# Cross attention of layers 1 to 3: where the maximum and the result are turned

## What was changed

In layers 1 and 3 `place_top` moves from behind the low weighing to behind the high weighing, and `put_top` from behind the fourth exponential to behind the second; `turn_result` moves from ahead of the first score piece of the third unit to behind its low weighing, and `put_result` to the start of the fourth unit. In layer 2 only `place_top` moves: from ahead of the first two score pieces to behind the high weighing. No instruction is added or taken away.

```diff
--- before.py
+++ after.py
@@ -1693,18 +1693,15 @@
                             pe.wait_ge(top_placed, UNITS * b + u + 2)
                             weights(*after(b, u, q, 1), 0)
                             weights(*after(b, u, q, 1), 1)
-                        if u == 2 and not paired:
-                            pe.wait_ge(mixed_out, 2 * (b + 1))
-                            turn_result()
-                        if paired and ahead_2:
-                            if u == 3:
-                                pe.wait_ge(heads_out, b + 1)
-                            place_top(*after(b, u, q, 2)[:2])
                         if ahead_3:
                             scores(*after(b, u, q, 3), 0)
                             if paired:
                                 scores(*after(b, u, q, 3), 1)
                         weigh_high(b, u, q)
+                        if ahead_2:
+                            if u == 3:
+                                pe.wait_ge(heads_out, b + 1)
+                            place_top(*after(b, u, q, 2)[:2])
                         do_fill(2 * u)
                         if ahead:
                             weights(*after(b, u, q, 1), 2)
@@ -1713,14 +1710,10 @@
                         if ahead:
                             weights(*after(b, u, q, 1), 3)
                         weigh_low(b, u, q)
-                        if paired and u == 2:
+                        if u == 2:
                             pe.wait_ge(mixed_out, 2 * (b + 1))
                             pe.wait_ge(top_placed, UNITS * b + u + 3)
                             turn_result()
-                        if not paired and ahead_2:
-                            if u == 2:
-                                pe.wait_ge(heads_out, b + 1)
-                            place_top(*after(b, u, q, 2)[:2])
                         if ahead_3:
                             scores(*after(b, u, q, 3), 2)
                             if paired:
@@ -1815,14 +1808,12 @@
                             act.wait_ge(mixed_done, UNITS * b + u + 1)
                             exps(*after(b, u, q, 1)[:2], 0)
                             exps(*after(b, u, q, 1)[:2], 1)
-                        if paired and ahead_2:
+                        if ahead_2:
                             put_top(*after(b, u, q, 2))
                         do_fill(2 * u)
                         if ahead:
                             exps(*after(b, u, q, 1)[:2], 2)
                             exps(*after(b, u, q, 1)[:2], 3)
-                        if not paired and ahead_2:
-                            put_top(*after(b, u, q, 2))
                         keep_raw(b, u, q)
                         do_fill(2 * u + 1)
                         if prepare and split:
@@ -1953,7 +1944,7 @@
                     for u in range(UNITS):
                         ahead_3 = project or u + 3 < UNITS
                         following = after(b, u, q, 3)[:2]
-                        if paired and u == 3:
+                        if u == 3:
                             put_result(b)
                         if ahead_3:
                             find_top(*following, 0)
@@ -1963,8 +1954,6 @@
                             do_low(2 * u - 1)
                         if u == 1:
                             share_out(b, 1 - q)
-                        if not paired and u == 2:
-                            put_result(b)
                         if ahead_3 and not paired:
                             find_top(*following, 1)
                         do_low(2 * u)
```

## The program it belongs to

```python
q = _split_heads(query @ Wq.T + bq)          # 16 heads of 16
k = _split_heads(key @ Wk.T + bk)
v = _split_heads(value @ Wv.T + bv)
scores = jnp.einsum('bhqd,bhkd->bhqk', q, k) / jnp.sqrt(jnp.float32(D_K))
scores = jnp.where(m, scores, NEG_INF)       # layers 1 and 3 only
p_attn = jax.nn.softmax(scores, axis=-1)
p_attn = jnp.where(m, p_attn, 0.0)           # layer 1 only
x = jnp.einsum('bhqk,bhkd->bhqd', p_attn, v)
x = x.transpose(0, 2, 1, 3).reshape(B, S, D_MODEL)
return x @ Wo.T + bo
```

## Where the time went without the edit

| | |
|---|---|
| time, median of 3 runs | 5495.09 us (5494.82 to 5500.47) |
| time of the profiled execution | 5495.3 us |
| its span | 5493.5 us |
| TensorE matmul busy | 4670.9 us (85%) |
| VectorE busy | 3178.7 us (58%) |
| ScalarE busy | 2452.6 us (45%) |
| GpSimd busy | 2328.3 us (42%) |

### One profiled run, no edit

One profiled execution on the slowest core, in us unless ns is written; L12 is line 12 of the kernel. 1 busy time (PEld: TensorE's weight loads), 2 busy tenths in 40 slices (PEclk: granted clock), 3 DMA queues, 4 the chain that ended last, 5 costly groups with the idle time before them and its releaser, 6 DMA issues. The chain is left out here.

```text
span 5493.5 us, 110147 instructions
## 1 busy us (share of the span) xinstructions
PE 4670.9 (85%) x43448; PEld 3251.5 (59%) x43448; DVE 3178.7 (58%) x6656; ACT 2452.6 (45%) x5263; POOL 2328.3 (42%) x2354
## 2 busy tenths in 40 slices
PE   5787878795899997779978989759979999977898
PEld 3466666684566666646646666435545666667565
DVE  4667676345666664444456666556556666644444
ACT  1455545321566662144435566322225666521554
POOL 1466767300466661033316666323315666600332
PEclk9899999866999996689989999879989999966899
DMA  1433232001344330011033343111114333200110
GB/s 51 155 97 111 95 114 92 28 0 36 85 111 106 102 84 8 3 62 46 31 82 98 99 118 106 30 38 44 47 42 105 96 97 105 75 14 2 54 46 31
DMA packets 238295, 376.94 MB, mean 69 GB/s; under 512 B 87696, under 2 KB 154616, under 8 KB 237626
## 3 DMA queue, kind: packets, MB, share of 16 engines
q1 hardware_dynamic: 237888, 371.31, 23.6%
HBM read 208.73 MB, written 28.54 MB: 43 GB/s over the span
## 5 line engine op out<-in xcount | busy, mean ns | idle before, releaser
L1841 DVE TENSOR_REDUCE cross_top_parts<-cross_score_ps 128x1 f32<-128x512 f32 (+3 forms) x1536 | 845.4, 571 | 553.0 <-PE cross_score_ps L1565 550.6
L1541 POOL TENSOR_TENSOR cross_probs_low<-cross_probs 128x512 f16<-128x512 f32 (+1 forms) x768 | 656.7, 879 | 955.7 <-ACT cross_probs L1767 955.4
L1541 POOL TENSOR_TENSOR cross_probs_low<-x_norm_t 128x512 f16<-128x512 f32 (+1 forms) x768 | 658.2, 878 | 338.1 <-ACT x_norm_t L1767 337.6
L2203 PE MATMUL ffn_up_ps<-ffn_xnt_high,ffn_w_up_high 128*128 128x512 f16 x992 | 390.4, 394 | 149.5 <-POOL ffn_w_up_low L2160 83.6
L2306 DVE TENSOR_TENSOR ffn_hid_low<-ffn_hid_piece,ffn_hid_high 128x512 f16<-128x512 f32 (+1 forms) x384 | 385.0, 1009 | 198.8 <-ACT ffn_hid_piece L2258 99.3
L1580 PE MATMUL cross_weight_ps<-cross_q_parts,cross_k_rows 98*128 98x128 f16 (+3 forms) x4992 | 468.9, 225 | 34.6 <-issue 14.6
L1565 PE MATMUL cross_score_ps<-cross_k_rows,cross_q_parts 33*128 33x512 f16 (+3 forms) x1280 | 436.2, 347 | 24.9 <-DVE cross_top_parts L1841 16.4
L1580 PEld LDWEIGHTS cross_weight_ps<-cross_q_parts,cross_k_rows 98*128 98x128 f16 (+3 forms) x4992 | 343.6, 101 | 176.3 <-issue 107.1
L2221 PE MATMUL ffn_out_ps<-ffn_w_down_high,ffn_hid_high 128*128 128x256 f16 (+1 forms) x1536 | 419.8, 273 | 8.2 <-DVE ffn_hid_low L2306 8.2
L2221 PE MATMUL ffn_out_ps<-ffn_w_down_high,ffn_hid_low 128*128 128x256 f16 (+1 forms) x1536 | 418.5, 272 | 0.0
L2221 PE MATMUL ffn_out_ps<-ffn_w_down_low,ffn_hid_high 128*128 128x256 f16 (+1 forms) x1536 | 418.4, 272 | 0.0
(11 more groups left out here) (307 smaller groups left out, 10965.2 us busy)
## 6 DMA issues: line engine op xcount, KB each, us to landing
cross_k_rows<-cross_k_high SPq DMA_DIRECT2D x768, 100.1 KB, 2.2
cross_k_rows<-cross_k_low SPq DMA_DIRECT2D x384, 100.1 KB, 2.2
cross_ctx_high<-kept_ctx_high SPq DMA_DIRECT2D x45, 800.5 KB
cross_ctx_low<-kept_ctx_low SPq DMA_DIRECT2D x45, 800.5 KB
x_res<-in_ctx SPq DMA_DIRECT2D x48, 512.0 KB, 5.4
cross_ctx<-in_ctx_t SPq DMA_DIRECT2D x15, 1601.0 KB, 7.5
kept_ctx_high<-cross_ctx_high SPq DMA_DIRECT2D x16, 800.5 KB, 9.7
kept_ctx_low<-cross_ctx_low SPq DMA_DIRECT2D x16, 800.5 KB, 11.1
```

The costliest lines, as they stand in the source:

```text
L1541: pool.tensor_tensor(probs_low[u % 2][0:m, t0:t0 + k, :], probs[u % 2][0:m, t0:t0 + k, :], upper_half(m, u % 2, t0, t0 + k), ALU.subtract) ...
L1841: dve.tensor_reduce(top_parts[:, u % 2, n:n + 1], score_ps[n % 2][:, 0:w], AX.X, ALU.max).then_inc(part_found, 1)
L2203: mm = pe.matmul(bank[0:w, :], wp[:, c, part * hidden + a:part * hidden + a + w], xp[:, c, h * BANK:(h + 1) * BANK], start=(c == 0 and j = ...
```

## Measured

New time over old: 1.0105, so slower.

The changed kernel took 5557.8 us (median of 4 runs, 5552.78 to 5560.39) against 5497.78 us for the kernel before, measured beside it: a ratio of 1.0105, 95% interval 1.0092 to 1.0118. It is slower by about 60 us. The span of the profiled execution is 5558.6 us.

What follows compares the result with a forecast made beforehand. The prediction took TensorE to bound both kinds of cross attention, layer 2 less tightly. About 10 us from layer 2, nothing mid-stage from layers 1 and 3 and about 10 us from last batches gave 5475 us, 8 in 10 between 5452 and 5491.

Steps and rivals of the forecast that it cites:

- The step that failed: Layers 1 and 3, mid-stage: instructions stay the same in number, so nothing was counted.
- 10 us of gain: Layer 2, maximum's turning moved off the chain: 1.2 us a batch, 19 us in 16, of which about 10 us kept.
- rather than 0.4: Layer 2, units behind a short or missing fill: join, turning and semaphore step leave the chain, about 0.4 us each.
- the wait for the placed keys: Layer 2: two of three savings a batch lie before this SyncE-set wait (1.66 us) and are partly waited for there.
- The forecast of about 10 us there: Last batch of each layer: no fills cover the chains, maximum waits for less; about 10 us for all three layers.
- The rival in the forecast: Layer 2: late maximum holds ScalarE's fill copies up 0.2 us a unit, 26 us, so 5521 us; slower by over 0.2%: 0.05.

Runs made afterwards that it cites:

- run 12: Not a run number, 12 counts batches; the run: changed kernel with the maximum turned ahead of the high weighing in all three layers, 5552.46 us.

## Afterwards

### Why the prediction was wrong

The forecast was 5475 us, 20 us faster; measured were 5557.8 us, 60 us slower.

**The main cause.** In layers 1 and 3, where TensorE had no time to spare, the change moved two small pieces of its work, the turning of the maximum and that of the result, from cheap places to dear ones. The two layers grew by 52.9 us, of 60 in all. With both pieces at cheap places again (the maximum turned between a score piece and the high weighing, the result in the third unit's wait again) the kernel took 5510.56 us and the two layers were 14.3 us longer than before, so 38.6 of the 52.9 us are theirs.

- *The turning of the maximum* costs 0.14 us between the low weighing and a score piece, and 0.25 us between the high weighing and a fill. That is 0.10 to 0.11 us in each unit that turns it there. With the third unit alone as before, a batch is still 0.89 us longer (43.78 against 42.89 us): 0.63 us of it is this price, as moving the maximum ahead of the high weighing gave that much back, and 0.26 us is left in units 1 and 5 (below). Standing beside the scores but ahead of the high weighing, the step costs 0.15 us again. The extra 0.10 us is paid at its start: the first fill follows the high weighing by 0.40 to 0.41 us, the turning follows it by 0.50; behind the low weighing the turning comes after 0.41 us and the score piece, which uses 33 rows of the array, after 0.42. The Trainium skill, TensorEngine Tiling (Array Packing), Key Properties, says that changing the tiling mode, not just the tile, drains the engine; the trace is in line with it, since the turning uses a narrow strip of the array between two runs that use all of it. That it is the drain, and not something else in that change of shape, was not tested by itself.
- *The turning of the result* (0.66 us for its four matmuls) had been free: in the third unit TensorE waits 0.63 us for VectorE, which is late there, and the turning lay just in that wait. Behind the low weighing it is paid (0.95 instead of 0.42 us to the next score piece), and the wait is still there, empty. Putting the third unit back alone took the kernel to 5526.36 us.
- *The clock.* Behind the empty wait TensorE's clock now and then falls to its lower level, and the batch takes 1.5 us longer: 2 of 26 batches of layers 1 and 3 in the changed kernel, none before. With the maximum moved beside the scores and the gap left empty, it was 12 of 26, which ate up what that move gives: 5552.46 us. With the third unit as before it was none. In the fifth unit, where the wait for VectorE is 0.25 us since the change, the same happened to 1 batch of 26 in the changed kernel, to 1 with the third unit as before, and to 3 with both pieces moved.

**The step that failed.** The forecast said of layers 1 and 3 that the instructions stay the same in number, and put their term at nothing; it came to 52.9 us. The number of matmuls is the same, but the price of a step depends on its neighbours, and on whether it lies in a wait. The wait in the third unit could not be read directly: where the result was turned, none showed, because that work filled it. A wait of 0.24 us for VectorE one score piece earlier was the only hint.

**Layer 2.** The forecast kept 10 us of gain from a wait of 19.7 us in 300 us ahead of the maximum's turning. That wait did vanish, but 12.8 us of it came back at the score pieces and ahead of the weights. Units 1 and 5, behind an empty or short fill, are on average of batches 3 to 15 0.10 us shorter (4.80 and 4.84 us, from 4.90 and 4.94) rather than 0.4, and units 7 and 8 are 0.12 to 0.15 us longer, again by the dearer place of the turning, which the forecast left out: with the maximum turned ahead of the high weighing, unit 8 was back at 4.11 us, as before, and units 1 and 5 were 0.20 us shorter than before. What could be saved ahead of the sixth unit met the wait for the placed keys, as forecast: it grew, and in five batches of the changed kernel's profile TensorE's clock fell behind waits of 2.15 to 2.41 us and the batch took some 44 us instead of 41. That this loss comes from the change is not shown: the kernel before has two such batches, and two other runs with the same layer 2 code have one between them. Layer 2 as a whole moved by +7.1 us, which is no more than the same code differs by in layer 2 from one profile to another (649.6 to 658.7 us, against 650.9 before). The 10 us forecast did not come.

**The last batches.** The forecast of about 10 us there did not come either: the last batch of layer 1 took 33.8 us against 32.9 before, by the same start times. It took TensorE to be waiting on the chain there. But in the last 24 us of layer 1 before the change TensorE was busy for 22.04 us, at a granted clock of 0.50, and it waited for the copied maximum only once in that batch, for 0.47 us. So there was little to gain. With both pieces at cheap places the batch took 33.35 us; the rest of its growth was not followed.

**The rival in the forecast**, that ScalarE would get the maximum too late in layer 2 and hold its fill copies up, had the right sign by the wrong cause: the time was lost in the other two layers, on TensorE. In layers 1 and 3 ScalarE's order was tested too: with its copy late again the kernel took 5603.7 us, not less. In layer 2 it was not tested.

What stays open: with both pieces at cheap places layers 1 and 3 are 14.3 us longer than before. Of that, 0.26 us a batch sits in units 1 and 5, and three batches of 1.6 us more in the fifth unit. In the fifth unit the step from weights to score piece takes 0.87 us in place of 0.73, with a wait for VectorE in it, so that the turning seems to have been partly free there before; this is read from the trace and was not tested, and for the first unit the cause is open. Some 5 us of the profiled difference lie outside the three layers.

### What to carry to other kernels

Before moving a step on a full engine, ask what its old place cost: work that shows no wait around it may be filling one, and it becomes dear at a place where nothing is waited for. Price a small matmul by its neighbours, from the start of the one before to the start of the one behind it, not by its own length: 0.22 us in the rows, 0.14 or 0.25 us in the stream. And count matmuls per stretch rather than busy time, which fell by only 1.3 of 150 us in layer 1 while the matmuls fell by 2.3%.

### What the runs showed of the hardware

Waits of well under a microsecond stood ahead of falls of TensorE's clock. Behind idle stretches of 0.23 and 0.63 us close together the granted clock of a 4 us stretch read 0.64, and fill matmuls started 0.42 us apart instead of 0.21; in the batch before, with the same waits, it stayed at 1.00. In that run 12 of 26 batches lost about 1.5 us or more in this way, mostly every second one; where the 0.63 us were filled with work again, none did in that unit. Behind a single wait of 0.25 us in the fifth unit the clock read 0.50 from 1974 to 1977 us in the changed kernel, and in the batch before, with the same wait, 1.00 (1927.5 to 1931.5 us). A wait of 2.29 us in layer 2 was followed by a clock of 0.71.
